# Seven places in the units' programs moved by one to four units

## The chip, the cores and the metric

The kernel runs on one core of a Trainium2 chip. Its time is the device time of one execution in microseconds. Before the change it is 2954.44 us, the median of three runs (2953.69 to 2955.71).

## The reference

A vision tower of one layer over 64 images of 112x112. Each image becomes 65 tokens of 64 channels; then comes an attention layer, then a layer that reads its keys and values from tables by product keys. Cut to what is computed:

```python
h = tokens(x) @ W + b                          # Haar maps, resized to 8x8, plus one class token
h = h + attn(layernorm(h))                     # 8 heads of 8, unit q and k, position bias, softmax
def ffn(x):
    q = (x @ Wq).reshape(b, n, 8, 64) * 64 ** -0.5
    # product keys: two sets of 64 scores; the 16 best sums of pairs; softmax over them
    k = einsum('bnhk,bnhkd->bnhd', kv_scores, keys_table[ind])
    v = einsum('bnhk,bnhkd->bnhd', kv_scores, values_table[ind])
    sim = where(causal, einsum('bihd,bjhd->bhij', q, k), neg)
    return einsum('bhij,bjhd->bhid', softmax(sim), v) @ Wo
h = h + ffn(layernorm(h))
```

## The kernel before

The images go in ten passes of 5, 7, 7, 7, 7, 7, 7, 7, 5 and 5. A pass has eight heads, a head has 32 units of 128 table rows, so there are 2560 units, and one loop over slots g that every engine writes out for itself. Slot g works on unit g; `k = g // 32` is the head and `u = g % 32` the place in it.

A unit: TensorE spreads the pair sums of 128 table rows over all tokens into one of three PSUM banks (`spread_scores`, L830, two units ahead); ScalarE takes the exp into one of four buffers (`exp_unit`, L1016); VectorE zeroes what lies below the threshold (`mask_unit`, L1238); TensorE adds the rows of the table with these weights, as two records (`add_rows`, L842, one unit behind). L830 waits for the mask of three units before.

Around that ring lie, in every head, work for the head after next, for the attention over table rows of the head before, and for the next pass:
- Tiles (`TILE_START`, each 8 slots): up to four tiles of 110 to 128 tokens for a head. The step numbers count slots from the tile's start. TensorE computes scores at 0 (L783); ScalarE copies them at OUT (L987); VectorE finds the best at BEST (L1202 to L1206); GpSimd forms sums at CAND (L522); VectorE sorts 24 at TOP to TOP+4 (L1215, L1222, L1224); GpSimd computes threshold and shift at SHIFT (L535, L536, L539, L542, then L545); ScalarE takes the partition sum at ZSUM (L991 and its accumulator read) and rounds the high part at HIGH (L998); GpSimd forms the low part at LOW (L551); TensorE turns both at TURN (L794); ScalarE copies them at TURNED (L1006). Scores and turned parts share bank TK, so L794 waits for the copy of all scores before it.
- In every second head of the 7-image passes 128 tokens are picked out and served by gathered rows: 16 times an x_sum on VectorE (L1305), a gather on GpSimd (L602) and an addition (L1292). Such a head masks 327 columns and not 455. These picks fall in the head before it and in it.
- `attend(a, u)`: scores against the gathered keys at u = 3 (L857), values turned at 6, softmax over 4 to 12 with a subtraction and a multiply on GpSimd (L561, L565), weights turned at 13 (L868), copied at 15 (L1028), output at 16 (L873), added at 17.
- `front(p, q)`: the next pass's tokens, first layer norm, and eight attention tasks, one each 16 slots, in the heads 2 to 6 of a pass: scores (L717), exp (L962), turning (L726) at step 7, copy (L968) at 9, output (L735) at 11. Then `after_tasks`: projection and second layer norm (`layernorm(p, q, 1, ...)`).

The last pass has no front work beside it. In the seventh and eighth head of a pass the tasks are over.

The order of the instructions is the order of the functions called in a slot. On ScalarE it is the exp of the unit first, then OUT, ZSUM, HIGH, TURNED, then picks, `attend`, `front`. Each engine takes its instructions in order, and each step waits on semaphores of the steps it needs; a step that is moved keeps its waits.

Of the kernel before, what the change touches and what calls it, by code (L numbers as in the profile page):

```python
# [96 lines left out]
PICK_START = {CH * (k - 1) - 16: j for j, k in enumerate(PICKS)}  # L97
OUT, BEST, CAND, TOP, SHIFT, ZSUM, HIGH, ZINV, LOW, TURN, TURNED = 2, (2, 3, 5), 6, 8, 13, 15, 15, 16, 16, 17, 19

# [55 lines left out]
def after_tasks(p):  # L155

    return ATT + (4 if p == 0 else PERIOD) * (H - 1) + 16

# [41 lines left out]
def build(nc, d):  # L200
    with ExitStack() as ctx:
# [257 lines left out]
        def _(pool):  # L459
# [30 lines left out]
            def front(p, q):  # L490
                n, t, base = PASSES[p], tokens(p), H * p
                layernorm(p, q, 0, LN1)
                layernorm(p, q, 1, after_tasks(p) + 8)
                if q == NRM + 4:
# [61 lines left out]
            def attend(a, u):  # L556
                n = PASSES[a // H]
                s = by_image(s2[:, 0:n * L], n)
                if u == 6:
                    pool.wait_ge(s2_red, a + 1)  # L560
                    P.tensor_tensor(s, s, red2[:, 0, 0:n].unsqueeze(2).to_broadcast([L, n, L]), ALU.subtract)\  # L561
                        .then_inc(s2_sub, 1)
                if u == 12:
                    pool.wait_ge(s2_inv, a + 1)
                    P.tensor_tensor(s, s, red2[:, 1, 0:n].unsqueeze(2).to_broadcast([L, n, L]), ALU.mult)\  # L565
                        .then_inc(p2_ready, 1)
# [57 lines left out]
        def _(pe):  # L624
# [42 lines left out]
            def front(p, q):  # L667
# [44 lines left out]
                if j is not None:  # L712
# [6 lines left out]
                    last.then_inc(s_mm, 1)  # L719
                j = task_at(p, q, 7)  # L720
                if j is not None:
# [21 lines left out]
                if q == after_tasks(p) + 3:  # L743
                    pe.wait_ge(ot_out, p + 1)
                    mm(ps[0:128, FR, 0:t], w_proj[:, :], hx[:, 0:t], start=True, stop=True).then_inc(proj_mm, 1)
                layernorm(p, q, 1, after_tasks(p) + 8)

# [153 lines left out]
        def _(act):  # L901
# [28 lines left out]
            def front(p, q):  # L930
# [38 lines left out]
                if q == after_tasks(p) + 1:  # L969
                    act.wait_ge(ot_mm, p + 1)  # L970
                    A(xf[:, 0:t], ps[0:C, FR, 0:t], ACT.Copy).then_inc(ot_out, 1)
                layernorm(p, q, 1, after_tasks(p) + 8)

# [44 lines left out]
            def attend(a, u):  # L1018
# [4 lines left out]
                if u == 8:  # L1023
                    act.wait_ge(s2_sub, a + 1)
                    A(s2[:, 0:n * L], s2[:, 0:n * L], ACT.Exp).then_inc(s2_exp, 1)
                if u == 15:
                    act.wait_ge(pt2_mm, a + 1)
                    A(pt2[:, 0:n * L], ps[0:L, AT, 0:n * L], ACT.Copy).then_inc(pt2_out, 1)  # L1028
# [67 lines left out]
        def _(dve):  # L1096
# [21 lines left out]
            def front(p, q):  # L1118
# [57 lines left out]
                if q == after_tasks(p) + 4:  # L1176
                    dve.wait_ge(proj_mm, p + 1)
                    V.scalar_tensor_tensor(out=hf[:, 0:t], in0=ps[C:128, FR, 0:t], scalar=b_proj,
                                           in1=hf[:, 0:t], op0=ALU.add, op1=ALU.add).then_inc(h2_ready, 1)
                layernorm(p, q, 1, after_tasks(p) + 8)  # L1180

# [258 lines left out]
```

## Time and profile before

| | before |
|---|---|
| median of three runs | 2954.44 us |
| the profiled execution's own time | 2955.71 us |
| its span | 2953.9 us |
| TensorE busy (granted clock 0.996 on average) | 2860.3 us, 97% |
| TensorE weight loads | 1978.8 us, 67% |
| VectorE busy | 2519.9 us, 85% |
| ScalarE busy | 1765.6 us, 60% |
| GpSimd busy | 1599.6 us, 54% |

The span is one execution seen by the profiler. An engine's busy time says how much it did, not whether the end waited for it; the chain of waits says that. A matmul's record begins when it is issued and ends when its last column is out, so one that queues behind another has a longer record than one that finds the array empty. Idle time stands behind an instruction in brackets, with what ended it.

### The profile page before, as it was taken

The page shows a single profiled execution, that of the slowest core. Times are in us where ns is not written, and L with a number is a line of the kernel's source. Part 1 is how long each engine was busy: PE and PEld are TensorE (multiplying, and loading weights), DVE is VectorE, ACT ScalarE, POOL GpSimd, SP SyncE. Part 2 cuts the span into 40 slices and gives each one's busy share as a digit, 9 for nine tenths or more (in the row PEclk, how much of TensorE's full clock was granted, in tenths as well). Part 3 has the DMA queues.
Part 4 walks back from the last instruction along what each step waited for, and adds up shares of the span by engine and source line. Part 5 has one row for each costly group of instructions (what it writes and reads, how often), then busy time and mean ns, then how long its engine had stood idle before and what let it go on. Part 6 is the DMA issues. An engine that isn't in the chain of part 4 may idle for free.

```text
span 2953.9 us, 60017 instructions
## 1 busy us (share of the span) xinstructions
PE 2860.3 (97%) x16560; PEld 1978.8 (67%) x16560; DVE 2519.9 (85%) x10266; ACT 1765.6 (60%) x4888; POOL 1599.6 (54%) x3427
## 2 busy tenths in 40 slices
PE   8899999999999999999999999999999999999998
PEld 7867766666666666666666666666666666777776
DVE  4678889998899899988999899989998998788876
ACT  4466656565656555555556555655565666666665
POOL 2234456665666566655666566656665665343331
PEclk9999999999999999999999999999999999999999
DMA  9223212112111211121212111211121111101100
GB/s 209 65 47 82 54 31 33 31 34 42 30 33 34 41 26 33 34 42 31 34 34 40 33 33 34 39 33 33 33 39 32 34 34 35 26 21 26 27 21 19
DMA packets 121290, 117.48 MB, mean 40 GB/s; under 512 B 61491, under 2 KB 109310, under 8 KB 120958
## 3 DMA queue, kind: packets, MB, share of 16 engines
q1 hardware_dynamic: 105525, 83.84, 13.6%
q0 software_dynamic: 14336, 29.39, 5.9%
q8 instruction: 137, 2.24, 0.4%
q14 instruction: 196, 1.60, 0.3%
q10 hardware_dynamic: 1096, 0.41, 0.1%
HBM read 66.36 MB, written 9.84 MB: 26 GB/s over the span
## 4 chain that ended last, share of the span: by engine, by line
PE 60%; DVE 21%; POOL 8%; issue 7%; ACT 2%; ACTq 0%; DMA 0%; DVEq 0%; POOLq 0%
PE ps L842 33%; PE ps L830 12%; DVE wts L1238 8%; DVE x_sum L1305 2%; PE ps L766 2%; POOL x_rows L602 2%; PE ps L794 2%; PE ps L873 1%; DVE top L1222 1%; PE ps L735 1%; ACT wts L1016 1%; PE ps L717 1%; PE ps L783 1%; DVE cand_rest L1224 1%; DVE rest L1204 1%
## 5 line engine op out<-in xcount | busy, mean ns | idle before, releaser
L842 PE MATMUL ps<-wts,table 128*128 128x455 f32 (+2 forms) x5120 | 2005.9, 475 | 0.0
L1238 DVE SCALAR_TENSOR_TENSOR wts<-ps,wts 128x455 f32<-128x455 f32 (+2 forms) x2560 | 1345.6, 530 | 280.8 <-ACT wts L1016 266.6
L1016 ACT ACTIVATE wts<-ps 128x455 f32<-128x455 f32 (+2 forms) x2560 | 1178.0, 475 | 367.4 <-PE ps L830 343.8
L830 PE MATMUL ps<-st,spread 128*128 128x456 f32 (+2 forms) x2560 | 1288.2, 503 | 36.6 <-DVE wts L1238 28.7
L842 PEld LDWEIGHTS ps<-wts,table 128*128 128x128 f32 x5120 | 907.6, 190 | 139.7 <-issue 61.0
L830 PEld LDWEIGHTS ps<-st,spread 128*128 128x128 f32 x2560 | 484.3, 189 | 407.2 <-DVE wts L1238 278.2
L602 POOL DMA_INDIRECT x_rows<-folded,x_r x448 | 452.8, 1011 | 87.2 <-issue 79.1
L535 POOL TENSOR_SCALAR stat<-top 110x1 f32<-110x1 f32 (+1 forms) x268 | 70.6, 263 | 714.5 <-DVE top L1222 711.0
L522 POOL TENSOR_TENSOR cand<-best 110x15 f32<-110x15 f32 (+5 forms) x804 | 161.9, 228 | 175.9 <-DVE best L1206 174.4
L1305 DVE SCALAR_TENSOR_TENSOR x_sum<-iota,x_pf,x_at 128x69 f32<-128x69 f32 x448 | 181.0, 404 | 0.0
L794 PEld LDWEIGHTS ps<-ident,parts 110*128 110x128 f32 (+1 forms) x536 | 63.7, 141 | 139.1 <-issue 120.4
L1292 DVE SCALAR_TENSOR_TENSOR x_acc<-x_rows,x_w,x_acc 128x128 f32<-128x128 f32 x420 | 152.9, 364 | 0.0
L991 ACT ACTIVATE cand_e<-top,stat 110x16 f32<-110x16 f32 (+1 forms) x268 | 82.4, 307 | 110.3 <-POOL stat L542 109.3
L1006 ACT ACTIVATE st<-ps 128x220 fp32r<-128x220 f32 (+1 forms) x268 | 95.5, 357 | 82.6 <-PE ps L794 80.7
L545 POOL TENSOR_SCALAR sc<-sc,stat 110x64 f32<-110x64 f32 (+1 forms) x268 | 129.7, 484 | 27.0
L551 POOL TENSOR_TENSOR parts<-sc,parts 110x128 f32<-110x128 f32 (+1 forms) x268 | 123.9, 462 | 20.5 <-ACT parts L998 19.3
L794 PE MATMUL ps<-ident,parts 110*128 110x110 f32 (+1 forms) x536 | 99.7, 267 | 32.3 <-ACT sc L987 15.1
L539 POOL TENSOR_SCALAR stat<-stat,top 110x1 f32<-110x1 f32 (+1 forms) x268 | 107.9, 403 | 29.7
L506 POOL TENSOR_SCALAR kx<-hx,head_of 64x455 f32<-64x455 f32 (+1 forms) x80 | 108.3, 1354 | 27.9 <-PE ps L717 14.9
L1222 DVE MAX8 top<-cand_rest 110x8 f32<-110x69 f32 (+1 forms) x536 | 116.9, 218 | 0.0
L1066 ACT ACTIVATE x_r<-x_rf 128x4 uint32<-128x4 f32 x112 | 23.0, 205 | 149.7 <-DVE x_sum L1305 146.4
L783 PEld LDWEIGHTS ps<-w_sim,xh 128*110 128x110 f32 (+1 forms) x402 | 70.7, 176 | 54.8 <-issue 33.3
(185 smaller groups left out, 3805.8 us busy)
## 6 DMA issues: line engine op xcount, KB each, us to landing
st<-st SPq DMA_DIRECT2D x320, 114.0 KB
table<-in_table SPq DMA_DIRECT2D x128, 128.0 KB, 5.6
rz_row<-rz_dram SPq DMA_DIRECT2D x52, 165.0 KB
folded<-table SPq DMA_DIRECT2D x64, 128.0 KB, 2.5
x_rows<-folded,x_r POOLq DMA_INDIRECT x448
rz_row<-rz_dram SPq DMA_DIRECT2D x28, 228.0 KB
scratch<-in_x SPq DMA_DIRECT2D x7, 343.0 KB
rz_dram<-rz SPq DMA_DIRECT2D x52, 1.3 KB
```

Source lines behind the costliest of these rows:

```text
L522: last = P.tensor_tensor(cand[0:tt, RANK_BASE[i]:RANK_BASE[i + 1]].rearrange("p (a b) -> p a b", b=w), b0[:, a:b].unsqueeze(2).to_broadcas ...
L545: P.tensor_scalar(sc[0:tt, n % SCR, 0:NK], sc[0:tt, n % SCR, 0:NK], sn[:, 1:2], None, ALU.add)\
L551: P.tensor_tensor(parts[0:tt, :, 1, :].rearrange("p (k s) m -> p k s m", s=2), sc[0:tt, n % SCR, :].rearrange("p (s k m) -> p k s m", s=2, ...
L602: nc.gpsimd.indirect_dma_start(out=x_rows[:, r % SLOTS, :], out_offset=None, in_=folded[i], in_offset=bass.IndirectOffsetOnAxis(ap=x_r[:, ...
L794: last = tr(ps[0:128, TK, x * tt:(x + 1) * tt], parts[0:tt, 2 * x:2 * x + 2, :, :].rearrange("p k l m -> p (k l m)"), ident[0:tt, 0:tt])
L830: mm(ps[0:128, g % NA, 0:t], spread[:, q * 128:(q + 1) * 128], st[:, k % 2, ORDER[c // QUADS], 0:t], start=True, stop=True).then_inc(a_rea ...
L842: mm(ps[0:128, ACC + k % 2, 0:t], table[:, k % H, i, :], wts[:, g % RING, 0:t], start=(c == 0), stop=(c == CH - 1)).then_inc(out_done, 1)
L1016: A(wts[:, g % RING, 0:t], ps[0:128, g % NA, 0:t], ACT.Exp).then_inc(e_ready, 1)
L1222: V.max(top[0:tt, n % SCR, 8 * i:8 * i + 8], src).then_inc(top_ready, 1)
L1238: V.scalar_tensor_tensor(out=wts[:, g % RING, 0:t], in0=ps[0:128, g % NA, 0:t], scalar=0.0, in1=wts[:, g % RING, 0:t], op0=ALU.is_ge, op1= ...
L1292: V.scalar_tensor_tensor(out=x_acc[:, :], in0=row, scalar=w, in1=x_acc[:, :], op0=ALU.mult, op1=ALU.add).then_inc(x_add, 1)
L1305: V.scalar_tensor_tensor(out=x_sum[:, :], in0=iota[:, :], scalar=x_pf[:, r:r + 1], in1=x_at[:, :], op0=ALU.is_equal, op1=ALU.mult, accum_o ...
```

## The change

Seven numbers change, and no instruction, operand or wait:
- OUT from 2 to 1: ScalarE's copy of the scores one slot earlier.
- ZSUM from 15 to 14: the partition sum one slot earlier.
- TURN from 17 to 18: TensorE's turning of the parts one slot later.
- the projection's start from 16 to 14 slots after the last task, and the second layer norm from 24 to 20 slots after it, on all engines.
- GpSimd's multiply by the inverse sum from u = 12 to 11.
- TensorE's turning of the front weights from step 7 to 8.
- ScalarE's copy of the turned weights (L1028) from u = 15 to 14.

```diff
-OUT, BEST, CAND, TOP, SHIFT, ZSUM, HIGH, ZINV, LOW, TURN, TURNED = 2, (2, 3, 5), 6, 8, 13, 15, 15, 16, 16, 17, 19
+OUT, BEST, CAND, TOP, SHIFT, ZSUM, HIGH, ZINV, LOW, TURN, TURNED = 1, (2, 3, 5), 6, 8, 13, 14, 15, 16, 16, 18, 19
...
-    return ATT + (4 if p == 0 else PERIOD) * (H - 1) + 16
+    return ATT + (4 if p == 0 else PERIOD) * (H - 1) + 14
...
-                layernorm(p, q, 1, after_tasks(p) + 8)
+                layernorm(p, q, 1, after_tasks(p) + 6)
...
-                if u == 12:
+                if u == 11:
                     pool.wait_ge(s2_inv, a + 1)
...
-                j = task_at(p, q, 7)
+                j = task_at(p, q, 8)
                 if j is not None:
                     pe.wait_ge(s_exp, base + j + 1)
...
-                if u == 15:
+                if u == 14:
                     act.wait_ge(pt2_mm, a + 1)
```

How the order changes on ScalarE, in a head of the last pass from its slot 15 to slot 31, before. L1016 is the exp of a unit, L991 the partition sum, L998 the high part, L987 the score copy, L1006 the copy of the turned parts, L1028 the copy of the turned weights (`pt` is pt2):

```order
L991 ACTIVATE cand_e,stat<-top,stat 110x16
L998 ACTIVATE parts<-sc 110x4x32
L1028 ACTIVATE pt<-ps 65x325
L1016 ACTIVATE wts<-ps 128x325 x3
L987 ACTIVATE sc<-ps 110x128
L1016 ACTIVATE wts<-ps 128x325
L1006 ACTIVATE st<-ps 128x2x110
L1016 ACTIVATE wts<-ps 128x325 x7
L987 ACTIVATE sc<-ps 110x128
L1016 ACTIVATE wts<-ps 128x325 x5
L991 ACTIVATE cand_e,stat<-top,stat 110x16
L998 ACTIVATE parts<-sc 110x4x32
```

The same place after the change, from slot 14 on:

```order
L991 ACTIVATE cand_e,stat<-top,stat 110x16
L1028 ACTIVATE pt<-ps 65x325
L1016 ACTIVATE wts<-ps 128x325
L998 ACTIVATE parts<-sc 110x4x32
L1016 ACTIVATE wts<-ps 128x325 x2
L987 ACTIVATE sc<-ps 110x128
L1016 ACTIVATE wts<-ps 128x325 x2
L1006 ACTIVATE st<-ps 128x2x110
L1016 ACTIVATE wts<-ps 128x325 x6
L987 ACTIVATE sc<-ps 110x128
L1016 ACTIVATE wts<-ps 128x325 x5
L991 ACTIVATE cand_e,stat<-top,stat 110x16
```

The exp that stood before L991 stands behind it now, between L991 and L998. The score copy stands one exp earlier.

On TensorE, in the last pass around slot 9. L794 turns the parts, L830 and L842 are spread and row matmuls of the units; this is the piece of the difference:

```order
-L794 MATMUL ps<-ident,parts 128x110 x2
-L830 MATMUL ps<-st,spread 128x326
-L842 MATMUL ps<-wts,table 128x325
+L830 MATMUL ps<-st,spread 128x326
+L842 MATMUL ps<-wts,table 128x325
+L794 MATMUL ps<-ident,parts 128x110 x2
```

One unit's spread and row matmul now go ahead of the turning; the copy L1006 behind it keeps its slot.

On GpSimd, slots 11 and 12 of a head of a 7-image pass in which rows are gathered. L602 is a gather, L565 the multiply:

```order
-L602 DMA x_rows<-folded,x_r 128x128
-L565 TENSOR_TENSOR s<-s,red 65x455
+L565 TENSOR_TENSOR s<-s,red 65x455
+L602 DMA x_rows<-folded,x_r 128x128
```

The multiply passes one gather.

## Rows read from the trace of the kernel before

**Rows 1.** The page's summary: busy us of engines, and the chain by engine.

```profile
PE 2860.3 (97%) x16560; PEld 1978.8 (67%) x16560; DVE 2519.9 (85%) x10266; ACT 1765.6 (60%) x4888; POOL 1599.6 (54%) x3427
...
PE 60%; DVE 21%; POOL 8%; issue 7%; ACT 2%; ACTq 0%; DMA 0%; DVEq 0%; POOLq 0%
```

**Rows 2.** Busy time by stretch: length, engines' us, clock, DMA share.

```profile
1400.00:1700.00 300.00, 292.75 (x1642) 192.23 (x1640) 269.80 (x1123) 178.42 (x498) 187.76 (x379) 1.00 0.19 34
...
2600.00:2800.00 200.00, 199.73 (x1139) 149.80 (x1138) 162.71 (x660) 130.88 (x372) 76.13 (x214) 1.00 0.11 24
```

**Rows 3.** Groups by line: busy us, mean ns, idle before, releasers.

```profile
L830 PE MATMUL ps<-st,spread 128*128 128x456 f32 (+2 forms) x2560 | 1288.2, 503 | 36.6 <-DVE wts L1238 28.7 <-issue 2.4
...
L794 PE MATMUL ps<-ident,parts 110*128 110x110 f32 (+1 forms) x536 | 99.7, 267 | 32.3 <-ACT sc L987 15.1 <-issue 11.8 <-POOL parts L551 3.8
...
L991 ACT ACTIVATE cand_e<-top,stat 110x16 f32<-110x16 f32 (+1 forms) x268 | 82.4, 307 | 110.3 <-POOL stat L542 109.3
```

**Rows 4.** Timeline, last pass, ScalarE's slot 31: start, us, engine line [idle].

```profile
2834.16 0.56 PE L830 MATMUL ps<-st,spread 128*128 128x326 f32 x1
...
2834.76 0.44 ACT L1016 ACTIVATE wts<-ps 128x325 f32<-128x325 f32 x1 [0.26 <-PE ps L830]
...
2835.42 0.29 POOL L542 TENSOR_SCALAR stat<-stat,top 110x1 f32<-110x1 f32 x1
...
2835.74 0.31 ACT L991 ACTIVATE cand_e<-top,stat 110x16 f32<-110x16 f32 x1 [0.54 <-POOL stat L542]
...
2835.96 0.19 ACT L991 ACTIVATION_READ_ACCUMULATOR cand_e<-top,stat 110x1 f32 x1
...
2836.26 0.56 PE L830 MATMUL ps<-st,spread 128*128 128x326 f32 x1
...
2836.52 1.09 ACT L1016 ACTIVATE wts<-ps 128x325 f32<-128x325 f32 x3
...
2836.98 0.50 DVE L1238 SCALAR_TENSOR_TENSOR wts<-ps,wts 128x325 f32<-128x325 f32 x1 [1.25 <-ACT wts L1016]
...
2837.53 0.42 PE L830 MATMUL ps<-st,spread 128*128 128x326 f32 x1
```

**Rows 5.** Timeline, the same head, slot 15.

```profile
2821.96 0.44 ACT L1016 ACTIVATE wts<-ps 128x325 f32<-128x325 f32 x1 [0.25 <-PE ps L830]
...
2823.29 0.19 ACT L991 ACTIVATION_READ_ACCUMULATOR cand_e<-top,stat 110x1 f32 x1
...
2823.81 0.55 PE L830 MATMUL ps<-st,spread 128*128 128x326 f32 x1
...
2823.85 0.42 ACT L1028 ACTIVATE pt<-ps 65x325 f32<-65x325 f32 x1
...
2824.18 1.08 ACT L1016 ACTIVATE wts<-ps 128x325 f32<-128x325 f32 x3
```

**Rows 6.** Timeline, fifth pass, seventh head, slot 23.

```profile
1553.55 0.55 ACT L1016 ACTIVATE wts<-ps 128x455 f32<-128x455 f32 x1 [0.42 <-PE ps L830]
...
1554.73 0.19 ACT L991 ACTIVATION_READ_ACCUMULATOR cand_e<-top,stat 110x1 f32 x1
...
1554.73 0.72 PE L830 MATMUL ps<-st,spread 128*128 128x456 f32 x1
...
1555.70 0.73 PE L830 MATMUL ps<-st,spread 128*128 128x456 f32 x1
```

**Rows 7.** Timeline, fifth pass, fifth head, slot 23, with attention matmuls.

```profile
1481.48 0.94 PE L735 MATMUL ps<-vf,scratch 65*65 65x8 f32 x14
```

**Rows 8.** Timeline, fifth pass, third head, a wait for the score copy.

```profile
1399.26 0.38 PE L794 MATMUL ps<-ident,parts 110*128 110x110 f32 x2 [0.75 <-ACT sc L987]
```

**Rows 9.** Timeline, seventh head, slot 12; then the line by itself.

```profile
1541.77 1.12 DVE L1305 SCALAR_TENSOR_TENSOR x_sum<-iota,x_pf,x_at 128x69 f32<-128x69 f32 x1
...
1541.83 0.96 POOL L565 TENSOR_TENSOR s<-s,red 65x455 f32<-65x455 f32 x1
...
L1305 DVE SCALAR_TENSOR_TENSOR x_sum<-iota,x_pf,x_at x448: 261/275/1767, 389.9 to 2444.9; 128x69 f32<-128x69 f32 x150
```

More of the change, by code:

```diff
@@ L745, in front @@
                     mm(ps[0:128, FR, 0:t], w_proj[:, :], hx[:, 0:t], start=True, stop=True).then_inc(proj_mm, 1)
-                layernorm(p, q, 1, after_tasks(p) + 8)
+                layernorm(p, q, 1, after_tasks(p) + 6)
             def fold(q):
@@ L971, in front @@
                     A(xf[:, 0:t], ps[0:C, FR, 0:t], ACT.Copy).then_inc(ot_out, 1)
-                layernorm(p, q, 1, after_tasks(p) + 8)
+                layernorm(p, q, 1, after_tasks(p) + 6)
             def fold(q):
@@ L1179, in front @@
                                            in1=hf[:, 0:t], op0=ALU.add, op1=ALU.add).then_inc(h2_ready, 1)
-                layernorm(p, q, 1, after_tasks(p) + 8)
+                layernorm(p, q, 1, after_tasks(p) + 6)
             def fold(q):
```

## The prediction

> **What bounds the kernel now.** I read the page's two summaries first, then the table by stretch, the groups of instructions with the idle time before them, and last the timeline at the places that the change touches. In the summary TensorE is 97% busy and VectorE 85%, but the chain that ended last runs through TensorE for only 60% of the span and through VectorE for 21%, GpSimd 8% and "issue" 7% [rows 1]. So there are two regimes, and the table by stretch shows them [rows 2]: in the 7-image passes (1400 to 1700) VectorE is busy 269.8 of 300 us, in the last passes (2600 to 2800) 162.7 of 200, while TensorE is at 199.7 of 200.
>
> One unit is a closed ring: spread matmul (L830) into one of three banks, exp on ScalarE (L1016), mask on VectorE (L1238), which frees the bank for the spread three units on. In the light stretch a unit takes 0.70 us (three from L830 at 2834.16 to 2836.26 [rows 4]), with 7 images 0.97 us (1554.73 to 1555.70 [rows 6]). With three banks, the exp of unit n decides when the spread of unit n+3 can start. ScalarE takes its program in order: whatever stands in front of an exp and waits, holds the ring.
>
> The Trainium skill (Perfetto Trace Analysis, Identifying the Most-Contended Engine) says matmul busy time is a poor measure of headroom, as matmuls are pipelined. By the 97% at face value at most 94 us of TensorE idle time could be traded; by that rule the true figure may be another. The chain's 60% agrees that it is no bound by itself.
>
> **The change part by part.** No instruction is added or removed, no byte is moved, the DMA queue of SyncE is the same. Only the places of seven steps in the in-order programs shift, with the same waits in front of each. The steps, and what I give them:
>
> *Score copy one unit earlier (OUT), turning transposes one later (TURN).* Now the transposes L794 stand one unit behind the scores of the next tile and share their bank, so they wait for its copy L987, which sits behind the exp. TensorE lost 15.1 us there on L987, 11.8 on "issue" and 3.8 on GpSimd's low parts: 30.7 us named, 32.3 in all [rows 3]. That is the end of what this pair can give. How much is real is read at one such place [rows 8]: L794 starts at 1399.26 after 0.75 us idle. The copy L987 that released it stands in ScalarE's program behind an exp and behind copies that wait for VectorE. The transposes come free of that, but the next spreads still need masks of VectorE, which is busy 90% of this stretch [rows 2] and gets none of its work earlier. So of the 32.3 I give a third: -11 us. Ends: 0 and -32.
> The price: ScalarE now takes L987 before an exp whose spread is already there, and L1006 too, so this exp waits for a pair L842, the scores or transposes and the copy. That is about one unit of 0.70 to 0.97 us, and a mask may come about that late before its bank is missed. I count 0.1 us once a light head, below; the end is 268 copies at 0.1, 27 us.
>
> *Partition sum one unit earlier (ZSUM, 15 to 14), L991.* This is the term that decides. L991 needs the shift, which is ready at a fixed time: the last maximum L1222 and then four GpSimd steps, the last of which, L542, ends at 2835.71 [rows 4]. Nothing in the change makes it ready earlier, and L991 already waits for it (idle 0.54 us, start 2835.74; 109.3 us over the whole run [rows 3]). So it starts at the same time and now has the exp of unit 31 behind it instead of in front.
> - Light heads, slot 31: that exp ran at 2834.76. Now it starts when L991 and its accumulator read are through, 2835.96 + 0.19 = 2836.15. Plus 0.46 to the mask (2836.52 to 2836.98) and 0.50 for it: 2837.11. The spread three units on was issued at 2836.26, with 0.14 us spare (it took 0.56, one that queues behind nothing 0.42, at 2837.53): 2837.15 - 2836.26 - 0.14 = 0.75 late. Given back: the exp of the next unit waits behind L991 and L998 today (VectorE idle 1.25 us, its mask at 2836.98) and then no longer does: 0.25. Net 0.5.
> - Light heads, slot 15: here the copy of the turned weights (L1028) moves from 15 to 14 too, and stands before the same exp. The accumulator read of L991 ends at 2823.48, L1028 takes 0.33 until the next may start: exp at 2823.8 instead of 2821.96 [rows 5]. Mask ends 2824.8, the spread was issued at 2823.81: 0.9 late after its spare 0.13, and 0.1 for the late transposes in front: 1.0.
> - Ten heads are light (no front work and five images): 10 x 1.5 = 15 us. Eight more with five images have attention tasks beside them, whose matmuls cover most: 0.4 each, 3 us.
> - 7 images, seventh head of a pass (its tasks are over), slot 23: the exp of 1553.55 goes to 1554.92, its mask, which needs 0.6 us for 455 columns, ends at 1556.1, and the spread issued at 1555.70 queued for about 0.25 of its 0.73 us: 0.2 late [rows 6]. At slot 31 the same sum gives 0.45, as the units behind it are shorter, and at slot 15, with L1028, 0.7: 1.35 x 7 passes = 9.5 us. First and eighth head have no tasks at slot 15 either: I take 0.9 and 0.5, x 7 = 10 us.
> - 7 images, heads with tasks: at 1481.48 fourteen matmuls L735 take 0.94 us before the next spread, which covers an exp that is 1.4 us late [rows 7]. 35 heads at 0.1: 3.5 us. If that cover fails, each costs the 0.2 to 0.7 of the line above.
> Costs: 15 + 3 + 9.5 + 10 + 3.5 = 41 us.
>
> *Front transposes one unit later (L726), copy L968 where it was:* L968 now follows them at once and may hold an exp by 0.25 us where nothing covers it, but in those heads VectorE is behind. 0, with an end at 80 x 0.25 = 20.
>
> *GpSimd's multiply L565 before the gather and not behind it.* In the seventh heads the multiply ran at 1541.83 and x_sum beside it took 1.12 us, where the median of its line is 275 ns [rows 9]. A gather earlier it would be over by then: up to -0.85 x 7, about -5 us, if it is not another x_sum that is caught.
> The Trainium skill (SBUF — State Buffer, SBUF: two separate sides) says that a VectorE instruction with two SBUF inputs and a GpSimd one exclude each other for the whole instruction. The 1.12 us agree. By that rule a moved multiply catches whichever x_sum arrives during its 0.96 us, which the order of programs can't tell.
>
> *Projection two units, second layer norm four units earlier.* Its result is needed at slot 16 of the seventh head and is ready at 13 today; the same matmuls fall on units 0, 4, 8. VectorE, ScalarE and TensorE do the same work. 0, within 1 us a pass.
>
> Sum: 41 - 11 - 5 = +25 us, against the profiled execution's 2955.71 us (span 2953.9, 1.8 us around it), which lies 1.3 us above the median of 2954.44. From the median: about 2980 us, 0.8% slower.
>
> **The rivals.**
> A. The waits before L794 were the real loss, and the later exps are hidden since VectorE is behind them anyway. For it: the 0.75 us at one place [rows 8], VectorE at 90% [rows 2]. Against: that same 90% takes the gain. It gives 32.3 - 15 (light heads, where nothing hides) + 5: 2932 to 2945 us.
> B. Both happen only where there is slack, and the time stays: within 0.2% (5.9 us, about what this measurement can tell from no change), 2954 us. It needs costs half of mine and gains twice.
> C. More than forecast: the cover fails. The late exp makes VectorE itself wait in the heads where it is the bound, then 35 heads lose 0.7 at slot 15 and 0.4 at two others: 35 x 1.5 = 52 on top, or every x_sum of 28 heads is caught by the multiply, 28 x 0.85 = 24. 3005 to 3035 us. It decides where a mask today starts as soon as its exp is done, and not where VectorE is a whole unit behind.
>
> **How the numbers follow.** Forecast +6 to +50 us: 0.54. C: 0.12. B: 0.09. A: 0.25, since the slack of some 250 places is read from five of them. Slower by over 0.2%: 0.66, within: 0.09, faster: 0.25. The range goes from 2936 to 3018: below it lies half of A, above it half of C. The forecast's own range is 2961 to 3004.
>
> **What would show it.** Right: idle time of ScalarE before L991 on GpSimd L542 rises from 109.3 us in total [rows 3]; in the light heads one exp in a head starts 1.4 us late with L991 before it, and the spread three units on has idle time before it; in the last passes each head takes about 1.5 us more; idle before L794 falls from 32.3 to near 0, while idle before L830 by the mask (28.7 us) rises by more. Wrong: L830's idle time doesn't rise, or the 7-image passes become shorter by 3 us each, which would be rival A; a second sign for it is VectorE's share above 90% there. If the multiply decides, x_sum's longest of 1767 ns shows up more or less often.

## The result and the profile after

The changed kernel takes 3055.38 us, the median of four runs (3054.37 to 3055.56), against 2955.07 us of the kernel before on the same chip: a ratio of 1.0338, 95% interval 1.0321 to 1.0356. That is +100 us where +25 were forecast, and it lies above the range. The profiled execution took 3049.65 us, its span is 3047.8 us, the mean granted clock 0.997 (0.996 before). All times here are of executions at full clock; one execution of the pair's kernel below, 8692 us at a granted clock of 0.327, is left out.

The page's summary of the changed kernel (busy us and share of the span, then the chain that ended last), against [rows 1]:

```profile
PE 2906.8 (95%) x16560; PEld 1970.1 (65%) x16560; DVE 2558.6 (84%) x10266; ACT 1683.4 (55%) x4888; POOL 1599.7 (52%) x3427
...
PE 52%; DVE 24%; issue 9%; POOL 9%; ACT 6%; ACTq 0%; DMA 0%; DVEq 0%; POOLq 0%
```

The instructions are the same in number. The 94 us more of span hardly show in the busy shares; they show in the chain, where ScalarE goes from 2% to 6%, VectorE from 21% to 24%, and TensorE from 60% to 52%. TensorE's own busy time even rises by 46 us with the same clock. The matmuls did not get longer: the mean of L830 falls from 503 to 485 ns, and the records of all matmuls together add up to less than before (5751 against 5807 us). They overlap less, so that their union is longer.

The groups by line of the changed kernel (busy us, mean ns, idle before it and what ended that), against [rows 3]:

```profile
L830 PE MATMUL ps<-st,spread 128*128 128x456 f32 (+2 forms) x2560 | 1241.1, 485 | 101.7 <-DVE wts L1238 92.8
...
L991 ACT ACTIVATE cand_e<-top,stat 110x16 f32<-110x16 f32 (+1 forms) x268 | 82.6, 308 | 302.6 <-POOL stat L542 302.4
L1006 ACT ACTIVATE st<-ps 128x220 fp32r<-128x220 f32 (+1 forms) x268 | 95.7, 357 | 219.6 <-PE ps L794 219.6
L987 ACT ACTIVATE sc<-ps 110x128 f32<-110x128 f32 (+1 forms) x268 | 73.8, 275 | 249.5 <-PE ps L783 249.2
L1292 DVE SCALAR_TENSOR_TENSOR x_acc<-x_rows,x_w,x_acc 128x128 f32<-128x128 f32 x420 | 181.5, 432 | 0.0
```

The spread's wait for the mask rose from 28.7 to 92.8 us: the ring of three banks now breaks, as forecast. L991's wait for L542 rose from 109.3 to 302.4 us, as forecast. Two more of ScalarE's copies wait now as long as L991 does: L987 (41.9 us before) and L1006 (82.6 us before). And x_acc L1292, which the prediction didn't speak of, is longer (364 ns before).

The timeline of the changed kernel in the last pass (start, us, engine line, in brackets idle time before it), the places of [rows 4] and [rows 5]:

```profile
2908.80 0.29 POOL L542 TENSOR_SCALAR stat<-stat,top 110x1 f32<-110x1 f32 x1
...
2909.13 0.31 ACT L991 ACTIVATE cand_e<-top,stat 110x16 f32<-110x16 f32 x1 [1.63 <-POOL stat L542]
...
2909.43 0.42 ACT L1028 ACTIVATE pt<-ps 65x325 f32<-65x325 f32 x1
2909.76 0.42 ACT L1016 ACTIVATE wts<-ps 128x325 f32<-128x325 f32 x1
...
2910.21 1.02 DVE L1238 SCALAR_TENSOR_TENSOR wts<-ps,wts 128x325 f32<-128x325 f32 x2 [1.96 <-ACT wts L1016]
...
2910.76 0.42 PE L830 MATMUL ps<-st,spread 128*128 128x326 f32 x1 [0.69 <-DVE wts L1238]
...
2923.51 0.31 ACT L991 ACTIVATE cand_e<-top,stat 110x16 f32<-110x16 f32 x1 [1.84 <-POOL stat L542]
...
2923.81 0.42 ACT L1016 ACTIVATE wts<-ps 128x325 f32<-128x325 f32 x1
...
2924.26 1.03 DVE L1238 SCALAR_TENSOR_TENSOR wts<-ps,wts 128x325 f32<-128x325 f32 x2 [1.37 <-ACT wts L1016]
...
2924.82 0.41 PE L830 MATMUL ps<-st,spread 128*128 128x326 f32 x1 [0.70 <-DVE wts L1238]
```

Read slot 31 (the lower five): L991 starts when the shift is there, the exp comes behind it, the mask behind the exp, and TensorE stands 0.70 us before the spread; 0.75 was forecast. At slot 15 (the upper six) L1028 stands in between, and TensorE stands 0.69 us, where 0.9 was forecast. So the mechanism is right, and the idle time at these two places is near the forecast one in the changed kernel. How much of it belongs to the two steps that were priced there, a run below shows. The heads nevertheless grew by more: from head to head in the last pass 26.82 us became 29.05, +2.23 where 1.5 was forecast. The five-image passes together lost 40 us (18 forecast), the seven-image passes 56 us (7 forecast, net of the gains).

### The profile page after: what moved, and what is told of

It reads as the page before. It is cut to its first block, busy times and chain, and to the rows that moved or that the text cites. A ratio compares the mean times of both kernels' runs of the same rounds, so it can differ in the third digit from the quotient of the medians.

```text
span 3047.8 us, 60017 instructions
## 1 busy us (share of the span) xinstructions
PE 2906.8 (95%) x16560; PEld 1970.1 (65%) x16560; DVE 2558.6 (84%) x10266; ACT 1683.4 (55%) x4888; POOL 1599.7 (52%) x3427
## 4 chain that ended last, share of the span: by engine, by line
PE 52%; DVE 24%; issue 9%; POOL 9%; ACT 6%; ACTq 0%; DMA 0%; DVEq 0%; POOLq 0%
PE ps L842 26%; PE ps L830 11%; DVE wts L1238 11%; ACT wts L1016 4%; DVE x_sum L1305 2%; DVE top L1222 2%; PE ps L766 2%; PE ps L735 2%; POOL stat L539 1%; PE ps L783 1%; DVE rest L1204 1%; PE ps L717 1%; POOL stat L536 1%; PE ps L873 1%; DVE cand_rest L1224 1%
## 5 line engine op out<-in xcount | busy, mean ns | idle before, releaser
L842 PE MATMUL ps<-wts,table 128*128 128x455 f32 (+2 forms) x5120 | 2006.9, 475 | 0.0
L830 PE MATMUL ps<-st,spread 128*128 128x456 f32 (+2 forms) x2560 | 1241.1, 485 | 101.7 <-DVE wts L1238 92.8
L1016 ACT ACTIVATE wts<-ps 128x455 f32<-128x455 f32 (+2 forms) x2560 | 1124.7, 474 | 99.6 <-PE ps L830 92.2
L842 PEld LDWEIGHTS ps<-wts,table 128*128 128x128 f32 x5120 | 906.2, 190 | 106.7 <-issue 44.9
L830 PEld LDWEIGHTS ps<-st,spread 128*128 128x128 f32 x2560 | 482.6, 189 | 574.2 <-DVE wts L1238 491.7
L602 POOL DMA_INDIRECT x_rows<-folded,x_r x448 | 454.9, 1015 | 85.3 <-issue 83.5
L522 POOL TENSOR_TENSOR cand<-best 110x15 f32<-110x15 f32 (+5 forms) x804 | 161.0, 227 | 201.1 <-DVE best L1206 199.6
L991 ACT ACTIVATE cand_e<-top,stat 110x16 f32<-110x16 f32 (+1 forms) x268 | 82.6, 308 | 302.6 <-POOL stat L542 302.4
L1006 ACT ACTIVATE st<-ps 128x220 fp32r<-128x220 f32 (+1 forms) x268 | 95.7, 357 | 219.6 <-PE ps L794 219.6
L987 ACT ACTIVATE sc<-ps 110x128 f32<-110x128 f32 (+1 forms) x268 | 73.8, 275 | 249.5 <-PE ps L783 249.2
L1292 DVE SCALAR_TENSOR_TENSOR x_acc<-x_rows,x_w,x_acc 128x128 f32<-128x128 f32 x420 | 181.5, 432 | 0.0
L794 PEld LDWEIGHTS ps<-ident,parts 110*128 110x128 f32 (+1 forms) x536 | 75.1, 142 | 79.6 <-issue 41.9
L506 POOL TENSOR_SCALAR kx<-hx,head_of 64x455 f32<-64x455 f32 (+1 forms) x80 | 108.3, 1354 | 26.3 <-PE ps L717 13.3
L565 POOL TENSOR_TENSOR s<-s,red 65x455 f32<-65x455 f32 (+1 forms) x80 | 70.5, 882 | 89.2 <-DVE red L1268 89.1
L1204 DVE MATCH_REPLACE8 rest<-best,sc 110x64 f32<-110x64 f32 (+1 forms) x536 | 107.0, 205 | 0.0
```

The source lines that it names most:

```text
L522: last = P.tensor_tensor(cand[0:tt, RANK_BASE[i]:RANK_BASE[i + 1]].rearrange("p (a b) -> p a b", b=w), b0[:, a:b].unsqueeze(2).to_broadcas ...
L602: nc.gpsimd.indirect_dma_start(out=x_rows[:, r % SLOTS, :], out_offset=None, in_=folded[i], in_offset=bass.IndirectOffsetOnAxis(ap=x_r[:, ...
L830: mm(ps[0:128, g % NA, 0:t], spread[:, q * 128:(q + 1) * 128], st[:, k % 2, ORDER[c // QUADS], 0:t], start=True, stop=True).then_inc(a_rea ...
L842: mm(ps[0:128, ACC + k % 2, 0:t], table[:, k % H, i, :], wts[:, g % RING, 0:t], start=(c == 0), stop=(c == CH - 1)).then_inc(out_done, 1)
L1016: A(wts[:, g % RING, 0:t], ps[0:128, g % NA, 0:t], ACT.Exp).then_inc(e_ready, 1)
L1204: V.match_replace(rest[0:tt, side, :], top8, s, LOWEST).then_inc(best_ready, 1)
```

## The experiments

Each is the kernel before, or the changed kernel, with the named numbers moved. Times are medians with the ratio to the kernel before and its 95% interval; differences are taken to the kernel before as timed beside each group (2957.87, 2956.57, 2955.40, 2956.23 and 2955.57 us). The cost of a head, where one is given, is how much longer the distance from its first L842 to the next head's first L842 is than in the kernel before; where heads of seven images are named it is the mean over the third to seventh pass. "Dense" heads are those of a 7-image pass that mask 455 columns (first, third, fifth, seventh); the others mask 327.

The theories: *forecast's* (the partition sum decides, other waits are covered); *H*, the held exp (any step that waits ahead of an exp holds the ring and costs); *P*, the shut-out (GpSimd keeps VectorE's x_acc waiting); *additive*; and *I* or *J*, in which the moves feed each other.

**Each move alone.** Six kernels.

```diff
e1_zsum        -ZSUM = 15                     +ZSUM = 14
e2_out         -OUT = 2                       +OUT = 1
e3_turn        -TURN = 17                     +TURN = 18
e4_front_turn  -L726 at task step 7           +at 8
e5_pt2copy     -L1028 at u == 15              +at u == 14
e6_norm_mult   -after_tasks +16, norm +8,     +after_tasks +14, norm +6,
                L565 at u == 12                L565 at u == 11
```

> The kernel before with the partition sum alone one slot earlier (ZSUM 15 to 14). If the exp held behind this sum carries most of the +100 us (my forecast's theory), this alone gives +50 to +80 us. If the three ScalarE steps that wait for TensorE (score copy, copy of the turned parts, front copy) carry it, this gives +10 to +30. If the excess in the 7-image heads is VectorE's additions of gathered rows (L1292) being shut out by GpSimd, that shows here only if the late exp is what shifts them: L1292's mean of 364 ns would rise to over 400.

> The kernel before with the score copy alone one slot earlier (OUT 2 to 1). By the held-exp theory in its wide form (every ScalarE step put in front of an exp whose spread is ready costs) +10 to +30 us, with ScalarE's idle time before L987 rising from 41 to about 200 us. By the forecast's theory 0 to -10, since it frees the transposes L794 (32 us idle before them in the kernel before).

> The kernel before with the turning of the parts alone one slot later (TURN 17 to 18). It takes away the idle time before L794 (32.3 us) in any theory. Forecast's theory: -11 us. Wide held-exp theory: the copy L1006 now waits for TensorE with an exp behind it, ScalarE idle before L1006 from 81 to about 200 us, and the sum is 0 to +20 us.

> The kernel before with the turning of the front weights alone one slot later (step 7 to 8). Forecast's theory: 0 us. Wide held-exp theory: at most 80 x 0.25 = 20 us, of it +5 to +10 real.

> The kernel before with one place moved: the copy of the turned weights (L1028) at unit 14 instead of 15. Theory H (wide held exp: any wait that is put ahead of an exp holds the ring): the matmuls of those weights wait for GpSimd's gather L565 and the turning, which are ready near slot 14, so the copy now waits ahead of exp 15 and costs some 0.3 us a head in the 76 heads with a predecessor, +15 to +30 us. Forecast's theory (the copy adds only its own 0.33 us, and only beside the partition sum): +0 to +5 us. Theory P (GpSimd shuts VectorE's x_acc out): no GpSimd instruction moves, so mean of L1292 stays near 364 ns and the time within 0.2%.

> The kernel before with the projection two units and the second layer norm four units earlier and GpSimd's multiply L565 at unit 11 instead of 12. Forecast's theory: 0 within 10 us for the norm and -5 us for the multiply, so -5 to 0 us. Theory P: the multiply in front of the gather lengthens the x_sum or x_acc that it meets: mean of L1305 or L1292 rises by over 20 ns, +5 to +20 us. Theory H: the layer norm's copies on ScalarE stand ahead of exps in the first head alone, +0 to +5 us.

| kernel | us | ratio, interval | against before | wait that it adds on ScalarE |
|---|---|---|---|---|
| e1_zsum | 2972.72 | 1.0049, 1.0032 to 1.0065 | +14.9 | L991: 110 to 287 us |
| e2_out | 2984.4 | 1.0087, 1.0071 to 1.0104 | +26.5 | L987: 42 to 214 us |
| e3_turn | 2958.53 | 1.0002, 0.9992 to 1.0011 | +0.7 | L1006: 83 to 239 us |
| e4_front_turn | 2959.5 | 1.0004, 0.9994 to 1.0014 | +1.6 | L968: 46 to 114 us |
| e5_pt2copy | 2959.79 | 1.001, 1.0001 to 1.002 | +3.2 | L1028: 3 to 100 us |
| e6_norm_mult | 2965.23 | 1.0033, 1.0021 to 1.0046 | +8.7 | L991: 110 to 125 us |

The partition sum alone is not the term that decides: the score copy alone costs more. Nor does theory H hold as a rule that every wait costs: two waits of about the same total, 177 and 172 us added, cost 15 and 26 us, and 97 us more before L1028 cost 3, where theory H named 15 to 30. (The expectation of e5_pt2copy calls L565 a gather; it is the multiply.) The 156 us added before L1006 cost 1 us net, but there a gain is in the sum as well. The 8.7 us of e6_norm_mult fit none of its three theories: the means of x_sum and x_acc don't rise (404 and 354 ns). The groups of e2_out and of e3_turn:

```profile
L794 PE MATMUL ps<-ident,parts 110*128 110x110 f32 (+1 forms) x536 | 98.3, 265 | 14.5 <-issue 7.8 <-POOL parts L551 4.5 <-ACT sc L987 0.9
...
L987 ACT ACTIVATE sc<-ps 110x128 f32<-110x128 f32 (+1 forms) x268 | 74.0, 276 | 214.3 <-PE ps L783 201.2 <-issue 12.6
```

```profile
L794 PE MATMUL ps<-ident,parts 110*128 110x110 f32 (+1 forms) x536 | 96.2, 260 | 1.2 <-issue 0.9
L1006 ACT ACTIVATE st<-ps 128x220 fp32r<-128x220 f32 (+1 forms) x268 | 95.7, 357 | 239.1 <-PE ps L794 191.3 <-issue 41.8 <-DVE kv L1248 5.9
```

In both, the 32.3 us that TensorE stood before L794 go down to 14.5 and to 1.2 [rows 3], and neither kernel is faster. In e2_out the second, fourth and sixth heads, which mask 327 columns, lose 0.75, 0.83 and 0.65 us each, the last pass's heads 0.82, the dense heads with tasks nothing over 0.1: the copy costs little in the heads where VectorE has most to do (the eighth, with 327 columns too, loses 0.34). In e3_turn the transposes are later and the copy L1006 stayed at 19, so it waits for them. The net of 1 us hides both signs: the second, third and fifth heads gain 0.51, 0.17 and 0.31 us each, the fourth and sixth lose 0.39 and 0.44, the last pass's heads 0.24. The relaxed kernel below moves the copy along.

The six sum to 55.6 us of the 100. The rest had to be between moves, so parts of the changed kernel were put back:

```diff
e7_after_zsum15   the changed kernel, -ZSUM = 14         +ZSUM = 15
g3_after_out2     the changed kernel, -OUT = 1           +OUT = 2
h2_after_pc15     the changed kernel, -L1028 at u == 14  +at u == 15
```

> The changed kernel with the partition sum back at unit 15. Additive theory (each move has its own price, as alone): the changed kernel's +100 us less the 15 of the partition sum alone, 3040 us. Theory I (the moves feed each other: several held exps within four units leave the mask no slack): much more comes back than 15 us, to 2995 to 3020 us, and the mean of L1292 falls from 432 to under 400 ns. Forecast's theory (the partition sum is the term that decides): 2955 to 2975 us.

> The changed kernel with the score copy back at two units behind the scores (OUT 2). Additive theory: the 26 us of that move alone come back, 3029 us. Theory I: 40 to 70 us come back, 2985 to 3015 us. Forecast's theory: at most 27 us, 3028 us or more, or even slower, as the transposes lose the gain of 11.

> The changed kernel with the copy of the turned weights L1028 alone put back to unit 15. Theory J: the whole interaction goes, as it does when the partition sum is put back: 2998 to 3015 us (3055 less 40 to 57), and the mean of L1292 falls from 432 to under 385 ns. Additive theory: the 3 us of this move alone come back, 3052 us.

Measured: 2991.42 us (1.0117, 1.0100 to 1.0134), 3027.48 us (1.0239, 1.0222 to 1.0256) and 3021.66 us (1.0224, 1.0207 to 1.0241). Against the changed kernel's 1.0338 putting back the partition sum gives 65 us (15 alone), the score copy 29 (26 alone), L1028 34 (3 alone). So the score copy is additive, the forecast's term after all decides, but in company: with it go L1028 and others. For the partition sum the measured time is just below what theory I named, for the score copy the additive theory's, for L1028 somewhat above what theory J named.

**The pair, and a control.**

```diff
g4_zsum_pc     the kernel before, +ZSUM = 14, +L1028 at u == 14
g8_zsum_norm   the kernel before, +ZSUM = 14, +after_tasks +14, norm +6, L565 at u == 11
```

> The kernel before with two places moved together: the partition sum at unit 14 and the copy of the turned weights L1028 at unit 14. Theory J (the pair: exp 15 stands behind the shift and then behind the copy, its mask comes so late that the spread of unit 18 waits, and in the sparse heads x_acc L1292 starts so late that GpSimd's candidates and L512 shut it out): some 0.4 us at unit 18 of each head beside the 15 + 3 of the two alone, and 1 us more in some 20 sparse heads: +45 to +65 us, 3002 to 3022 us, and the mean of L1292 rises from 364 to over 400 ns. Additive theory: +18 us, 2975 us, L1292 at 367 ns or less.

> The kernel before with the partition sum at 14 and, beside it, the projection and layer norm earlier and the multiply L565 at unit 11. Theory J: these two don't meet, so 15 + 9 us, about 2981 us. Rival (the multiply delays the shift on GpSimd, so that the earlier partition sum waits longer): over 2995 us, and mean of L1292 over 400 ns.

The pair takes 3000.47 us (1.0149, 1.0129 to 1.0169), +45.1 where the two alone give 14.9 + 3.2 = 18.1: theory J. The control takes 2983.4 us (1.0095, 1.0078 to 1.0112), +28.0 against 14.9 + 8.7: some 4 us of company, within what the intervals leave open, and x_acc stays at 365 ns. The copy L1028 alone (e5_pt2copy) and in the pair:

```profile
L1028 ACT ACTIVATE pt<-ps 65x455 f32<-65x455 f32 (+1 forms) x80 | 41.1, 514 | 100.2 <-PE ps L868 99.8
```

```profile
L1028 ACT ACTIVATE pt<-ps 65x455 f32<-65x455 f32 (+1 forms) x80 | 40.1, 501 | 7.7 <-PE ps L868 7.5
```

Behind the late L991 the copy finds its data ready: it hardly waits any more, and what it adds is its own run time. The timeline of e1_zsum and then of the pair at one place, fifth pass, fourth head, slot 15:

```profile
1436.65 0.31 ACT L991 ACTIVATE cand_e<-top,stat 114x16 f32<-114x16 f32 x1 [2.27 <-POOL stat L542]
...
1436.95 0.42 ACT L1016 ACTIVATE wts<-ps 128x327 f32<-128x327 f32 x1
...
1437.48 0.53 ACT L1028 ACTIVATE pt<-ps 65x455 f32<-65x455 f32 x1
...
1437.82 0.44 DVE L1292 SCALAR_TENSOR_TENSOR x_acc<-x_rows,x_w,x_acc 128x128 f32<-128x128 f32 x1
...
1437.96 0.42 PE L830 MATMUL ps<-st,spread 128*128 128x328 f32 x1
...
1438.44 0.59 POOL L522 TENSOR_TENSOR cand<-best 114x32 f32<-114x32 f32 x3
```

```profile
1451.04 0.31 ACT L991 ACTIVATE cand_e<-top,stat 114x16 f32<-114x16 f32 x1 [2.27 <-POOL stat L542]
...
1451.35 0.53 ACT L1028 ACTIVATE pt<-ps 65x455 f32<-65x455 f32 x1
...
1451.78 0.42 ACT L1016 ACTIVATE wts<-ps 128x327 f32<-128x327 f32 x1
...
1452.23 0.50 DVE L1238 SCALAR_TENSOR_TENSOR wts<-ps,wts 128x327 f32<-128x327 f32 x1 [0.57 <-ACT wts L1016]
...
1452.65 1.83 DVE L1292 SCALAR_TENSOR_TENSOR x_acc<-x_rows,x_w,x_acc 128x128 f32<-128x128 f32 x1
1452.79 0.42 PE L830 MATMUL ps<-st,spread 128*128 128x328 f32 x1 [0.50 <-DVE wts L1238]
1452.83 0.59 POOL L522 TENSOR_TENSOR cand<-best 114x32 f32<-114x32 f32 x3
...
1453.38 0.94 POOL L512 TENSOR_TENSOR scratch<-scratch,red 65x455 f32<-65x455 f32 x1
```

Alone, the partition sum is followed by the exp 0.30 us later, and the spread comes with no idle time before it. In the pair the exp comes 0.74 us after L991, the copy's 0.43 us being added, and TensorE stands 0.50 us. The wait of L991 uses the slack up (e1_zsum costs this head nothing), and what the copy adds is paid. By heads the pair costs 0.95, 0, 0, 0.92, 0, 0.95, 0.72 and 0.93 us. Nearly all of its company lies in the 7-image passes, most in the fourth, sixth and eighth heads. In the last pass's heads the two almost add: 0.49 and 0.23 us alone, 0.81 together.

In the same place x_acc, 0.33 us long in the kernel before, takes 1.83 us and ends at 1454.48, 0.16 us after L512. The Trainium skill (SBUF — State Buffer, SBUF: two separate sides) says that a VectorE instruction with two SBUF inputs and a GpSimd one that reads SBUF exclude each other; the overlap with L522 and L512 agrees, though by its record x_acc started first. 14 of the 420 x_acc are longer than 1.5 us in the pair, and 14 in the changed kernel, each time one in the fourth and one in the sixth head of the seven 7-image passes; before, the longest takes 0.748 us. Does that cost anything by itself?

**The shut-out.** L512 on one image of the seven, in the kernel before and in the pair.

```diff
-    P.tensor_tensor(e, e, red[:, j % 2, 0, 0:n].unsqueeze(2).to_broadcast([L, n, L]),
+    P.tensor_tensor(e[:, 0:1], e[:, 0:1], red[:, j % 2, 0, 0:1].unsqueeze(2).to_broadcast([L, 1, L]),
-    A(expo[:, j % 2, 0:t], expo[:, j % 2, 0:t], ACT.Exp).then_inc(s_exp, 1)
+    A(expo[:, j % 2, 0:t], expo[:, j % 2, 0:t], ACT.Exp, scale=0.01).then_inc(s_exp, 1)
```

These two kernels leave out the subtraction for the other images, so their output is not the reference's.

> The kernel before with GpSimd's subtraction L512 done on one image of the seven, so that it takes some 0.15 us instead of 0.96 (the maximum stays in for the other images, and the exp behind it is scaled by 0.01). It is the base line of the next run. By both theories a little faster than before, 0 to 30 us, as VectorE and ScalarE wait less for it.

> The kernel of the pair (partition sum at 14, copy of the turned weights at 14) with the same short L512. Theory P (L512 is what holds x_acc L1292 at the third, fifth and seventh... sparse heads of a pass): against its own base line the pair costs 46 us less some 15 to 20, that is +24 to +33 us, and the mean of L1292 lies within 25 ns of the base line's. Rival (the x_acc is long because VectorE is late, and costs nothing by itself): the pair costs +40 to +50 us against its base line as before.

Measured: 2936.13 us (0.993, 0.9913 to 0.9946) and 2977.97 us (1.0074, 1.0057 to 1.0091). The short L512 saves 20 us by itself. The pair costs 41.8 us against this base line, 45.1 before. The same place in the pair with the short L512:

```profile
1440.70 0.42 DVE L1292 SCALAR_TENSOR_TENSOR x_acc<-x_rows,x_w,x_acc 128x128 f32<-128x128 f32 x1
1440.85 0.42 PE L830 MATMUL ps<-st,spread 128*128 128x328 f32 x1 [0.52 <-DVE wts L1238]
1440.89 0.68 POOL L522 TENSOR_TENSOR cand<-best 114x32 f32<-114x32 f32 x3
...
1441.54 0.28 POOL L512 TENSOR_TENSOR scratch<-scratch,red 65x65 f32<-65x65 f32 x1
```

Not one x_acc is over 1.5 us now (mean 367 ns, the base line's is 357), and TensorE stands 0.52 us before the same spread all the same. Theory P falls as the explanation of the time: the long x_acc is real and striking, and the whole sum changes by 3 us without it, which the intervals don't tell from nothing. It isn't free where it stands, though. In the fourth and sixth heads, the only ones with a long x_acc, the pair costs 0.55 us with the short L512 against 0.92 and 0.95, so some 5 us in 14 heads go with it; the second head, which cost nothing, costs 0.34 us in these kernels. What is left goes with the held exp.

**The other direction.** If steps that wait ahead of an exp cost, what of taking them away?

```diff
f1_relax           the kernel before, +ZSUM = 16, ZINV = 17, TURN = 18, TURNED = 20
l1_zsum16          the kernel before, +ZSUM = 16, ZINV = 17
k1_relax_norm      f1_relax, +after_tasks +17, norm +9
k2_relax_turned21  f1_relax, +TURNED = 21
m1_relax_ptc10     f1_relax, +L968 at task step 10
```

> A try at a faster kernel: the kernel before with every wait ahead of an exp one unit further from what it waits for: partition sum at 16, its inverse at 17, transposes at 18, turned copy at 20, all else as before. If waits ahead of an exp cost in the direction that the change showed, taking them away gives back some 5 to 15 us: 2942 to 2952 us. If the kernel before already sits where a later step only makes the next tile wait, it is 2954 to 2975 us.

> The kernel before with the partition sum one unit later (16) and its inverse at 17, the transposes and all else as before. If the relaxed kernel's gain of 7 us is the partition sum's wait for GpSimd (110 us idle on ScalarE before L991, gone in the relaxed kernel), this alone gives 3 to 8 us: 2948 to 2953 us. If it is the transposes' wait for L987 (32 us idle on TensorE, gone too), this alone gives nothing: within 2 us of the kernel before.

> The relaxed kernel (partition sum 16, inverse 17, transposes 18, turned copy 20) with the projection and the second layer norm one unit later (17 and 9). Since two and four units earlier cost 9 us, one later may give 2 to 5 us more: 2943 to 2947 us. If the cost of the earlier ones was the seventh head's x_sum beside GpSimd's multiply, the same 2948 us; if the layer norm becomes late for the next pass, over 2952 us.

> The relaxed kernel with the turned copy L1006 at 21 instead of 20, three units behind its transposes: its waits on L794 (60 us) go. If such a wait ahead of an exp still costs, 2943 to 2947 us; if the room of two units suffices, 2948 us; if the next head's first spread now waits for it, over 2955 us.

> The relaxed kernel with the copy L968 of the front's turned weights one unit later (10), three units behind its transposes L726. L968 waits 46 us for them ahead of an exp in the kernel before. If such a wait costs in the heads with tasks, 2 to 6 us more: 2942 to 2946 us. If VectorE, which is behind there, hides it, 2948 us within 2; if the matmuls L735 a unit behind now wait for the copy, over 2951 us.

| kernel | us | ratio, interval |
|---|---|---|
| f1_relax | 2948.11 | 0.9976, 0.9966 to 0.9986 |
| l1_zsum16 | 2961.1 | 1.0021, 1.0012 to 1.003 |
| k1_relax_norm | 2954.98 | 0.9995, 0.9986 to 1.0005 |
| k2_relax_turned21 | 2949.92 | 0.998, 0.997 to 0.999 |
| m1_relax_ptc10 | 2949.74 | 0.9981, 0.9972 to 0.999 |

The relaxed kernel is 7 us faster than the kernel before. Its groups:

```profile
L794 PE MATMUL ps<-ident,parts 110*128 110x110 f32 (+1 forms) x536 | 96.3, 260 | 1.1 <-issue 0.9 <-ACT sc L987 0.2
L1006 ACT ACTIVATE st<-ps 128x220 fp32r<-128x220 f32 (+1 forms) x268 | 95.8, 358 | 74.8 <-PE ps L794 60.1 <-issue 14.6
...
L991 ACT ACTIVATE cand_e<-top,stat 110x16 f32<-110x16 f32 (+1 forms) x268 | 80.1, 299 | 0.0
```

I had put the gain down to L991, whose wait is gone. l1_zsum16 has the same 0.0 there and is 5.5 us slower than before, so that reading falls, and the transposes with their copy moved along are worth 0.0045 of the time, 13 us, in its company. Why a partition sum without any wait costs 5.5 us wasn't settled. A third unit of room (k2) and a wait less for L968 (m1, 43.8 us to none) give nothing, and a later projection and layer norm (k1) cost 6 us.

## Why the prediction was wrong

Right: the sign; that L991 starts when it did and drags the exp behind it; that L794's idle time goes; that L830's wait for the mask rises. Right by luck are the idle times at the two places: 0.75 and 0.9 us forecast for partition sum and L1028, 0.70 and 0.69 measured in the changed kernel. In the pair's kernel, where only these two are moved, the same two spreads of the last pass stand 0.40 and 0.50 us, and a head costs 0.81 us, not 1.5.

Forecast and result lie 75 us apart. By the runs, about 26 of them are the score copy, 12 the gain that didn't come, 14 projection, norm and multiply, 4 the pair, 2 the front transposes, and some 18 arise only with more moves together; each of these figures carries an interval of some 3 to 6 us.

The terms, by the prediction's own steps:

| step | forecast | measured |
|---|---|---|
| partition sum and L1028, held exps | +41 | +45.1 as a pair on the kernel before; 65 given back by the first, 34 by the second, in the changed kernel |
| score copy one unit earlier | 0.1 us a light head, end +27 | +26.5 alone, 29 given back |
| transposes later, with the gain at L794 | -11, ends 0 and -32 | +0.7 alone |
| front transposes | 0, end +20 | +1.6, not told from nothing |
| projection, norm and multiply | -5 | +8.7 |

- **The score copy is the step that was mis-sized.** The prediction wrote its price down (268 copies at 0.1, 27 us) and then took that as an outer end, with 0.1 us in light heads alone. It measured 26.5: 0.82 us a head of the last pass, 0.65 to 0.83 in the second, fourth and sixth heads. That the outer end of 27 comes so near is chance, since the cost lies in some heads and not in each of 268 copies. L987 now waits there for matmuls that stand behind a pair of L842, with an exp behind it, just as L991 waits for GpSimd; of two steps that hold the same exp only one was priced.
- **The gain was taken for one that comes free.** L794's idle time went from 32.3 to 1.1 us, but the wait moved to L1006, which had kept its place (82.6 to 219.6 us). Only with that copy moved too is a gain there: 13 us between l1_zsum16 and f1_relax. That this is near the 11 forecast says little, as it is another move, beside a later partition sum.
- **The cover was read at one place of one kind of head.** The fourteen matmuls L735 at slot 23 of a dense head [rows 7] were taken for 35 heads with tasks at 0.1 us each. The pair costs nothing in the second, third and fifth heads, though L735 stands at slots 7 and 23 of a head and not at 15; so the matmuls are not what covers there. In the fourth and sixth it costs 0.92 and 0.95 us. What tells them apart is on the trace of the kernel before, and it is the sign that rival C named. VectorE's idle time before the mask of unit 16, whose exp stands behind L991 there, is by heads 0.77, 0, 0, 0.39, 0, 0.39, 0.36 and 1.55 us (means of the third to seventh pass): where a mask already waited for its exp, the pair costs, and where VectorE was still behind, it doesn't. No run changed how far VectorE is behind, so this is a match in all eight heads and not a test. The mask after x_acc in the kernel before, same head and slot as above:

```profile
1433.31 0.50 DVE L1238 SCALAR_TENSOR_TENSOR wts<-ps,wts 128x327 f32<-128x327 f32 x1 [0.39 <-ACT wts L1016]
```

Against that the light and the seventh heads cost less than forecast (0.8 for 1.5, 0.72 for 1.35). The pair costs the five-image passes 13 us for 18, the seven-image passes 33 for 23, so the sum of 41 came near 45.1 by errors of both signs. Rival C named this failure of cover, and 35 heads for it; it failed in two of the five heads of a pass that have tasks.

- **The multiply and the projection.** At the place of [rows 9] the x_sum behind the moved multiply takes 0.28 us in e6_norm_mult, as forecast. But some four slots earlier in the same heads another x_sum, beside the subtraction L561, takes 1.67 us instead of 1.10 (means of seven), and the mean of all x_sum stays at 404 ns: the prediction's own "if", that another is caught. The kernel is 8.7 us slower, and 0.97 us of it lies in each sixth head of a 7-image pass, between its unit 26 and the next head, where the projection and its copies now stand (the copy L971 two units earlier at 25, the projection L745 at 28, the norm's first matmul L654 at 31). At the units 11 to 13, beside the multiply, no head loses anything. So it is the projection and norm, put at "0, within 1 us a pass", that cost. Which wait there passes it on was not followed; the two moves were not timed apart.
- **The sum.** Terms were added as if each had its own slack. Of the 100.3 us the pair accounts for 45.1, the score copy for 26.5, norm and multiply for 8.7, the two transposes for 2.3 and the partition sum with the norm for 4.4: 87.0. The other 13.3 us arise with more moves together. In the last pass's heads, where the pair (0.81), the score copy (0.82), the late transposes (0.24) and the rest (0.07) give 1.9 us, the whole change costs 2.23. Which moves share the difference was not tried further.

## What to carry to other kernels

In an engine that takes its program in order, a step moved ahead of the critical step is priced by whether the ring has slack just there, not by how long it waits: 177 and 172 us of added waiting cost 15 and 26 us, 97 us cost 3. Two small delays put before the same critical step are priced together, since the first uses the slack and the second is paid (15 and 3 us alone, 45 together); where there is little slack to begin with, as in the last pass, they nearly add. When a producer is moved later, try its consumer moved as well, or the wait may only change its place; and read the cover of a wait in every kind of head or stage before multiplying by their number.

## What the runs showed of the hardware

An x_acc on VectorE that met GpSimd's L522 and L512 took 1.83 us instead of 0.33, and ended only when the GpSimd instructions, one right behind the other, were through. In the last of the seven passes, where L512 takes 0.72 us and not 0.94, x_acc takes 1.62 us and again ends 0.16 us after it. The distance of the starts does not decide whether it is caught: x_acc started 180 to 196 ns ahead of L522 at the 14 places of the pair, and all 14 were long, and 184 to 198 ns ahead at the same 14 places with the short L512, where each took 0.42 or 0.43 us and L522's three took 0.68 instead of 0.59. In both it had started first by the record. What decides is not shown. The most conspicuous lengthening in the trace (x_acc from 364 to 432 ns on average, 28.6 us of VectorE's time in all) was worth 3 us in the sum of the pair, and some 5 in the heads where it stands, of the 100.
